# Where ScalarE and VectorE do the ternary weights' sums and conversion in a two-layer transformer kernel

**Profile.** One profiled execution on the slowest core, in us unless ns is written; L12 is line 12 of the kernel. 1 busy time (PEld: TensorE's weight loads), 2 busy tenths in 40 slices (PEclk: granted clock), 3 DMA queues, 4 the chain that ended last, 5 costly groups with the idle time before them and its releaser, 6 DMA issues.

```text
span 2816.4 us, 47218 instructions; the slowest of 8 cores (2802.4 to 2816.4 us)
## 1 busy us (share of the span) xinstructions
PE 2291.8 (81%) x16756; PEld 1278.1 (45%) x16756; DVE 960.0 (34%) x1832; ACT 1149.8 (41%) x1936; POOL 421.6 (15%) x561
## 2 busy tenths in 40 slices
PE   3168988998988875299955576999999999999996
PEld 2057878887877761144321122333333333333342
DVE  5302221666200007377645554333222222212210
ACT  3132322322413300286002323774677747787610
POOL 0212221111111111000001222111111111100101
PEclk9579999999999985599976577999999999999998
DMA  9859999999898985699875258567855687755665
GB/s 247 187 109 169 167 180 164 176 167 174 164 173 147 172 214 169 189 268 311 213 165 181 90 174 268 164 162 196 234 162 161 169 242 187 181 161 159 182 198 139
DMA packets 162080, 516.60 MB, mean 183 GB/s; under 512 B 38576, under 2 KB 46896, under 8 KB 150976
## 3 DMA queue, kind: packets, MB, share of 16 engines
q0 software_dynamic: 59920, 224.11, 42.7%
q1 hardware_dynamic: 101216, 287.35, 33.6%
q10 hardware_dynamic: 720, 2.13, 0.3%
HBM read 1104.98 MB, written 97.52 MB: 427 GB/s over the span
## 4 chain that ended last, share of the span: by engine, by line
PE 58%; DMA 22%; issue 8%; DVE 5%; ACT 4%; DVEq 1%; SPq 1%; POOL 1%; ACTq 0%; POOLq 0%
DMA ring<-L_W,ov_i 11%; PE p L1494 9%; PE p L1469 8%; PE p L804 8%; PE p L815 7%; PE p L1569 7%; PE p L1447 6%; DMA wbuf<-L_W 4%; PE p L1120 3%; DMA ring<-L_W 3%; ACT expT L1587 3%; PE p L1523 3%; PE p L1138 2%; DVE expT L1610 1%; DMA xs<-xslot 1%
## 5 line engine op out<-in xcount | busy, mean ns | idle before, releaser
L1587 ACT ACTIVATE expT<-p,shcol 128x1024 bf16<-128x1024 f32 (+5 forms) x704 | 642.3, 929 | 273.4 <-PE p L1447 261.3
L1469 PE MATMUL p<-expT,v_ext 128*65 128x512 bf16 (+5 forms) x1408 | 379.9, 353 | 94.1 <-DVE expT L1610 83.8
L804 PE MATMUL p<-xTs,ring 128*128 128x128 bf16 x6144 | 379.6, 226 | 58.1 <-DMA ring<-L_W,ov_i 44.0
L815 PE MATMUL p<-ring,hT 128*128 128x256 bf16 x3072 | 366.4, 281 | 56.9 <-DMA ring<-L_W,ov_i 41.2
L804 PEld LDWEIGHTS p<-xTs,ring 128*128 128x128 bf16 x6144 | 369.8, 102 | 68.7 <-issue 64.1
L1494 PE MATMUL p<-wst 128*128 128x512 bf16 x1152 | 351.9, 386 | 6.7 <-DMA wst<-hsp 6.7
L815 PEld LDWEIGHTS p<-ring,hT 128*128 128x128 bf16 x3072 | 306.2, 101 | 110.3 <-issue 64.7
L1447 PE MATMUL p<-qrot,krot 32*128 32x512 bf16 (+5 forms) x1408 | 251.4, 354 | 15.0 <-SPq L323 11.3
L899 ACT ACTIVATE hT<-p,b1x 128x128 bf16<-128x128 f32 x512 | 146.1, 368 | 260.5 <-PE p L804 260.0
L1569 PE MATMUL p<-xch,wst 128*128 128x512 bf16 x1024 | 240.4, 388 | 7.4 <-ACT hst L1596 6.8
L1469 PEld LDWEIGHTS p<-expT,v_ext 128*65 128x65 bf16 (+1 forms) x1408 | 131.4, 114 | 247.9 <-issue 193.2
(11 more groups left out here) (223 smaller groups left out, 1923.8 us busy)
## 6 DMA issues: line engine op xcount, KB each, us to landing
ring<-L_W POOLq DMA_DIRECT2D x64, 2048.0 KB
wst<-w2t_sc SPq DMA_DIRECT2D x112, 512.0 KB, 4.2
wring<-L_W SPq DMA_DIRECT2D x64, 512.0 KB, 11.3
wst<-w1t_sc SPq DMA_DIRECT2D x64, 512.0 KB, 4.8
wst<-hsp SPq DMA_DIRECT2D x112, 256.0 KB, 4.7
wst<-wo_sc SPq DMA_DIRECT2D x56, 512.0 KB, 5.1
wbuf<-L_W SPq DMA_DIRECT2D x32, 512.0 KB, 4.6
wbuf<-L_W POOLq DMA_DIRECT2D x32, 512.0 KB, 5.2
```

Source lines behind the costliest of these rows:

```text
L804: ins = e.matmul(bank[n % 2][:, f * 128:f * 128 + 128], lhsT=ring[:, sl, c0:c0 + 128], rhs=xTs[:, j, a, :], start=(a == 0), stop=(a == 7))
L815: ins = e.matmul(bank[2 + n % 2][:, 0:256], lhsT=hT[:, j, f, :], rhs=ring[:, sl, f * 256:f * 256 + 256], start=(f == 0), stop=(f == 31))
L1469: ins = e.matmul(ps[0:65, k * 512 + lo:k * 512 + 512], lhsT=v_ext[0:rows, j, 2 * hp + k, :], rhs=expT[0:rows, n % 3, k, lo:512], start=(j ...
L1587: e.activation(expT[0:rows, n % 3, :, lo:512], pp[n % 2][0:rows, :].rearrange("p (k q) -> p k q", k=2)[:, :, lo:512], ACT.Exp, bias=eps_sh ...
```

**Timings so far.**

| what | value |
| --- | --- |
| time, median of 3 (lowest to highest) | 2823.79 us (2819.03 to 2832.63) |
| the profiled execution: time, span | 2817.99 us, 2816.4 us |
| busy, share of the span: PE, VectorE, ScalarE, GpSimd | 81%, 34%, 41%, 15% |
| mean granted clock of TensorE | 0.900 |
| layer 1's layernorm, first Sqrt on ScalarE (L920) | 1104.4 us, after a table load at 1103.1 us |
| DMA engines busy, 1080 to 1100 us | 0.18 |
| first and last matmul of v (L1138) | 1317.2 us, 1491.9 us |
| first matmul of scores (L1447) | 1503.9 us |
| a sum tile on ScalarE: Abs, and reading the accumulator | 1048 ns, 191 ns |
| emptying PSUM for q on ScalarE (128x512) | 687 ns |

**Reference program.**

```python
def _L1_attn_ref(resid, W_Q, W_K, W_V, W_O, ...):        # D_MODEL 1024, 32 heads, D_QK 32, 64 values a head
    q = jnp.einsum('bsm,hmd->bshd', resid, W_Q) + b_Q     # k and v alike
    q = _apply_rotary(q, sin, cos, ROT_DIM)               # k alike
    scores = jnp.einsum('bqhd,bkhd->bhqk', q, k) / SCALE
    pattern = jax.nn.softmax(jnp.where(mask, scores, -jnp.inf), axis=-1)
    z = jnp.einsum('bhqk,bkhr->bqhr', pattern, v_g).reshape(b, s, N_OV, D_OV)
    return jnp.einsum('bqhd,hdm->bqm', z, W_O)

def _ternary(w):
    scale = jnp.maximum(jnp.mean(jnp.abs(w)), 1e-08)
    w_t = jnp.clip(jnp.round(w / scale), -1.0, 1.0)
    return w + jax.lax.stop_gradient(w_t - w)

def _L1_ffn_ref(x, W1, b1, W2, b2):                       # W1 4096 x 1024, W2 1024 x 4096
    h = jax.nn.gelu(jnp.einsum('bsd,fd->bsf', x, _ternary(W1)) + b1, approximate=False)
    return jnp.einsum('bsf,df->bsd', h, _ternary(W2)) + b2

x = L0_attn_x                                             # 8 x 2048 x 1024
xn = _layernorm(x)
x = x + _L0_attn_ref(xn, ...) + _L0_ffn_ref(xn, ...)      # layer 0: Taylor attention, 8 experts
xn = _layernorm(x)
x = x + _L1_attn_ref(xn, ...) + _L1_ffn_ref(xn, ...)      # layer 1
```

**Patch.** ScalarE sums 28 of the 64 tiles at layer 0's end, ahead of the first Sqrt, and 36 beside q and k, two tiles in three steps; it issues the loads itself, into four buffers. The first two `Wb` loads are issued behind the gathers of tiles 14 and 15. Sine and cosine are one bf16 array with one load. Beside v, ScalarE empties PSUM and VectorE only converts, 36 tiles (`ND`) with three buffers each way; the other 28 are converted in chunk 0's attention, between the masks, from six buffers that lie where `wst` lies, so the queue of SyncE issues the first FFN pieces behind them. Nothing is converted in chunk 0's FFN. The copy of `wof1` to `wo_sc` goes from the v stage to chunk 1, in 16 parts, and v's bias is loaded in two halves.

```diff
+    wsum = at("wsum", (128, 4, 1024), F32, qk_off)
+    wabs = at("wabs", (128, 2, 1024), BF16, xs_off)
+    redc = at("redc", (128, 2, 32), F32, temps_end + 704)
+    assert temps_end + 960 <= nc.sbuf_usable_end, temps_end
+    tot = at("tot", (128, 2), F32, base0 + 64 * KB + 256)
+    thr = at("thr", (128, 2), F32, base0 + 64 * KB + 288)
+    nthr = at("nthr", (128, 2), F32, base0 + 64 * KB + 320)
...
+    bv_r = put("bv_r", (1, 1024), BF16)
+    toutd = put("toutd", (128, 3, 1024), BF16)
     Wb = put("Wb", (128, 2, 8, 512), BF16)
-    bv_r = put("bv_r", (1, 2048), BF16)
-    bv_r_end = cur[0]
-
-    wring = at("wring", (128, 8, 1024), F32, baseA)
-    wabs = at("wabs", (128, 2, 1024), BF16, baseA + 32 * KB)
...
+    wbufd = at("wbufd", (128, 3, 1024), F32, baseV)
+    wbuf = at("wbuf", (128, 6, 1024), F32, base0 + 64 * KB + 512)
     cur[0] = baseV
-    wbuf = put("wbuf", (128, 2, 1024), F32)
-    tout = put("tout", (128, 2, 1024), BF16)
...
+            if t >= 14:
+                w = t - 14
+                e.dma_start(out=Wb[:, w, :, :], in_=wqk1[w]).then_inc(s_wb[w], 16)
...
+    def sum_load(e, i):
+        n = i // 2
+        e.dma_start(out=wsum[:, i % 4, :], in_=(w1_1, w2_1)[i % 2][:, n * 1024:n * 1024 + 1024]
+                    ).then_inc(s_ws[i % 4], 16)
+    def sum_tile(e, i):
+        e.wait_ge(s_ws[i % 4], 16 * (i // 4 + 1))
+        if i >= 2:
+            e.wait_ge(s_abs, i - 1)
+        e.activation(wabs[:, i % 2, :], wsum[:, i % 4, :], ACT.Abs,
+                     accum_out=redc[:, i % 2, i // 2:i // 2 + 1]).then_inc(s_abs, 1)
+        if 1 <= i and i + 3 < 64 and not 25 <= i < 28:
+            e.wait_ge(s_abs, i)
+            sum_load(e, i + 3)
...
+        e.wait_ge(s_wp[63 % 4], 16 * (63 // 4 + 1))
+        for i in range(4):
+            sum_load(e, i)
+        for i in range(28):
+            sum_tile(e, i)
         norm(0)
...
     def d_pool(e):
-        e.dma_start(out=b2r[:], in_=b2_1).then_inc(s_b2r, 16)
-        e.dma_start(out=sincos[:, 0, :], in_=sin_in).then_inc(s_sc, 16)
-        e.dma_start(out=sincos[:, 1, :], in_=cos_in).then_inc(s_sc, 16)
-        e.dma_start(out=bv_r[:], in_=bv1).then_inc(s_bv, 16)
+        e.dma_start(out=bv_r[:], in_=bv1[:, 0:1024]).then_inc(s_bv, 16)
         e.dma_start(out=krot[:, :, T:T + VKV], in_=vk1, allow_slow_non_contiguous=True
                     ).then_inc(s_vk, 16)
-        for w in range(8):
+        for w in range(2, 8):
             if 2 <= w < 6:
                 e.wait_ge(s_qkp, 16 * (w - 1))
+            if w == 6:
+                e.wait_ge(s_vz, 1)
+                e.dma_start(out=v_ext[0:VKV, NT, :, 0:64], in_=vv1).then_inc(s_vv, 16)
             if w >= 6:
                 e.wait_ge(s_vp, 16 * (w - 5))
+            if w == 7:
+                e.dma_start(out=bv_r[:], in_=bv1[:, 1024:2048]).then_inc(s_bv, 16)
             e.dma_start(out=Wb[:, w % 2, :, :], in_=wqk1[w]).then_inc(s_wb[w % 2], 16)
-        e.wait_ge(s_vz, 1)
-        e.dma_start(out=v_ext[0:VKV, NT, :, 0:64], in_=vv1).then_inc(s_vv, 16)
-        e.dma_start(out=wo_sc, in_=wof1).then_inc(s_wos, 16)
-
+    ND = 36
     def d_sync(e):
-        for i in range(64):
-            if i >= 8:
-                e.wait_ge(s_abs, i - 7)
-            n = i // 2
-            e.dma_start(out=wring[:, i % 8, :], in_=(w1_1, w2_1)[i % 2][:, n * 1024:n * 1024 + 1024]
-                        ).then_inc(s_ws[i % 8], 16)
+        def load(i):
+            n = i % 32
+            e.dma_start(out=wbufd[:, i % 3, :], in_=(w1_1, w2_1)[i // 32][:, n * 1024:n * 1024 + 1024]
+                        ).then_inc(s_tl[0][i % 3], 16)
+        e.dma_start(out=sincos[:].rearrange("p a t -> p (a t)"), in_=sc_in).then_inc(s_sc, 16)
         e.dma_start(out=xnsp, in_=xnT[:]).then_inc(s_xsp, 16)
         e.wait_ge(s_rot, 64)
-        tern_load(e, 0)
-        tern_load(e, 1)
...
+        for i in range(3):
+            load(i)
+        for i in range(ND):
+            n = i % 32
+            e.wait_ge(s_td, i + 1)
+            if i + 3 < ND:
+                load(i + 3)
+            e.dma_start(out=(w1t_sc, w2t_sc)[i // 32][:, n * 1024:n * 1024 + 1024], in_=toutd[:, i % 3, :]
+                        ).then_inc(s_ts[0][i % 3], 16)
+            if i == 8:
+                e.dma_start(out=qsp, in_=qrot[:, 1:4, :, :]).then_inc(s_qs, 16)
         e.wait_ge(s_xsp, 16)
         e.wait_ge(s_qs, 16)
-
-
...
+        for k in range(3):
+            e.wait_ge(s_ts[0][k], 16 * (ND // 3))
+    def below(e, m, dst, src):
+        e.tensor_scalar(out=dst, in0=src, scalar1=nthr[:, m:m + 1], scalar2=None, op0=OP.is_lt)
+    def ternary(e, m, dst, src):
+        e.drain()
+        e.scalar_tensor_tensor(out=dst, in0=src, scalar=thr[:, m:m + 1], in1=dst, op0=OP.is_gt,
+                               op1=OP.subtract).then_inc(s_td, 1)
...
             ins.then_inc(s_qkb, 1)
-            e.wait_ge(s_ws[p % 8], 16 * (p // 8 + 1))
-            if p >= 2:
-                e.wait_ge(s_abs, p - 1)
-            e.activation(wabs[:, p % 2, :], wring[:, p % 8, :], ACT.Abs,
-                         accum_out=redc[:, p % 2, p // 2:p // 2 + 1]).then_inc(s_abs, 1)
-        e.drain().then_inc(s_sums, 1)
+            if p == 0:
+                for i in range(28, 31):
+                    sum_load(e, i)
+            if 4 <= p < 58:
+                for i in range(28 + 2 * (p - 4) // 3, 28 + 2 * (p - 3) // 3):
+                    sum_tile(e, i)
+            if p == 58:
+                e.drain().then_inc(s_sums, 1)
+        for n in range(64):
+            w, i = 4 + n // 16, n % 16
+            e.wait_ge(s_vp, n + 1)
+            if n == 0:
+                e.wait_ge(s_vz, 1)
+            e.copy(v_ext[:, i, (w - 4) * 8:(w - 4) * 8 + 8, 0:64],
+                   bank[4 + n % 4].rearrange("p (h r) -> p h r", h=8)).then_inc(s_ve, 1)
...
         e.memset(v_ext[:, NT, :, 64:65], 1.0).then_inc(s_vz, 1)
-        for n in range(64):
-            w, i = 4 + n // 16, n % 16
...
+        e.wait_ge(s_totp, 1)
+        e.tensor_scalar(out=thr[:], in0=bank[0][:, 0:2], scalar1=1.0 / (1024 * 4096),
+                        scalar2=1e-8, op0=OP.mult, op1=OP.max)
+        e.drain()
+        e.tensor_scalar(out=nthr[:], in0=thr[:], scalar1=-0.5, scalar2=None, op0=OP.mult)
+        e.drain()
+        e.tensor_scalar(out=thr[:], in0=thr[:], scalar1=0.5, scalar2=None, op0=OP.mult)
+        e.drain()
+        for i in range(ND):
+            e.wait_ge(s_tl[0][i % 3], 16 * (i // 3 + 1))
+            if i >= 3:
+                e.wait_ge(s_ts[0][i % 3], 16 * (i // 3))
+            below(e, i // 32, toutd[:, i % 3, :], wbufd[:, i % 3, :])
+            ternary(e, i // 32, toutd[:, i % 3, :], wbufd[:, i % 3, :])
...
+        def convert():
+            for j in range(64 - ND + 6):
+                i = ND + j
+                if i < 64:
+                    n = i % 32
+                    if j >= 6:
+                        e.wait_ge(s_td, i - 5)
+                    e.dma_start(out=wbuf[:, j % 6, :], in_=(w1_1, w2_1)[i // 32][:, n * 1024:n * 1024 + 1024]
+                                ).then_inc(s_tl[1][j % 6], 16)
+                if j >= 6:
+                    i -= 6
+                    n = i % 32
+                    e.wait_ge(s_td, i + 1)
+                    e.dma_start(out=(w1t_sc, w2t_sc)[i // 32][:, n * 1024:n * 1024 + 1024],
+                                in_=tout[:, i % 2, :]).then_inc(s_ts[1][i % 2], 16)
         for i, p in enumerate(stream):
             if p[0] == "f" and p[2] == 0:
                 c = p[1]
                 if c == 0:
-                    for k in range(2):
-                        e.wait_ge(s_ts[0][k], 16 * 16)
+                    convert()
...
-        tern_load(e, 32)
-        tern_load(e, 33)
+        e.dma_start(out=b2r[:], in_=b2_1).then_inc(s_b2r, 16)
         for c in range(4):
             for hp in range(16):
+                if c == 1:
+                    e.dma_start(out=wo_sc[:, 1024 * hp:1024 * hp + 1024],
+                                in_=wof1[:, 1024 * hp:1024 * hp + 1024]).then_inc(s_wos, 16)
                 if c == 0:
                     if hp >= 1:
                         denominators(c, hp - 1)
-                    tern_store(e, 32 + hp)
-                    tern_load(e, 34 + hp)
...
+        def low(i):
+            j = i - ND
+            e.wait_ge(s_tl[1][j % 6], 16 * (j // 6 + 1))
+            if j >= 2:
+                e.wait_ge(s_ts[1][i % 2], 16 * (j // 2))
+            below(e, i // 32, tout[:, i % 2, :], wbuf[:, j % 6, :])
+        def high(i):
+            ternary(e, i // 32, tout[:, i % 2, :], wbuf[:, (i - ND) % 6, :])
         def choose(hp):
             e.tensor_copy(pick[:, hp % 2, :].rearrange("p (k r) -> p k r", k=2),
                           CBc("ident")[0:32, 2 * hp:2 * hp + 2].unsqueeze(2).broadcast_to([32, 2, 64])
         for c in range(4):
             for hp in range(16):
                 if c == 0:
-                    for j in range(steps_of[c]):
```

(75 more changed lines are left out.)

**Outcome.** New time over old: 0.9715, so faster.

The kernel after took 2742.18 and 2754.82 us in its undisturbed executions. Its ratio to the kernel before is 0.9715 (95% interval 0.9672 to 0.9759), which is 80 us of 2823.79 (68 to 93): faster. Two further executions, of 2857.65 and 2931.90 us, had one die at a lower clock and are left out, as such ones of the other kernels are.

A forecast was written before the change was run, and what follows sets the result against it. The prediction took PE to set the kernel's end, with PE waiting on other engines or DMA in four places. Savings of 15 + 46 + 12 + 38 = 111 us gave 2713 us, range 2680 to 2755.

The forecast's parts named there:

- 111 us had been summed: Whole kernel: savings of 15 at layer 1's start, 46 in v, 12 in attention and 38 in the FFN.
- v: 192 to 146 us: v stage: ScalarE evicts, 36 tiles fit on VectorE; 138 us for 64 steps plus 8, saving 46 us.
- Start of layer 1: net 15 us: Layer 1's start: about 20 us of PE's wait for Wb go, less 5 us of delay from sum tiles.
- the 20 us forecast: Layer 1's start: of PE's 28.67 us wait for Wb, only some 8 us for the sin/cos load remain.
- about fit: Before ScalarE's first Sqrt: 28 sum tiles (14.7 MB) about fit into idle ScalarE and DMA time.
- The allowance of 5 us: Layer 1's start: delay allowed for the 28 sum tiles ahead of ScalarE's first Sqrt, 5 us.
- q and k stay bound by PE: q and k: 0.69 us of eviction and two thirds of a 1.24 us sum tile fit in 1.94 us steps.
- Chunk 0's attention: 12 us less: Chunk 0's attention: VectorE's work becomes about 7.3 us a head pair with 1.75 woven tiles; 12 us saved.
- The forecast's 131 us: Chunk 0's attention before the change: 131 us, or 8.2 us a head pair, falling to 118 us.
- Chunk 0's FFN: 38 us less: Chunk 0's FFN: 111 us paced by ternary tiles; without them 38 us are saved.
- The 72 us forecast for after: Chunk 0's FFN after: 256 matmuls take 56 us; half-clock start and late first pieces add 16.

**Why the prediction was right, and where its terms were not.**

The main cause of the measured gain is the v stage, and in it a cause to which the prediction gave no term: the copy of the output weights from fp32 to bf16 within DRAM no longer runs beside v. From v's first matmul to the first scores the stage went from 190.1 to 147.1 us, 43 of the net 72 us between the two profiles. With the copy alone moved to chunk 1 and cut into 16 parts, the kernel before gained 30 us (ratio 0.9892, 0.9863 to 0.9920), and the stage fell from 190.1 to 149.9. With the copy alone put back, the kernel after lost 20 us of the stage (167.4); its ratio of 0.9765 (0.9746 to 0.9785) is not clear of the 0.9715 of the kernel after.

Point by point:

- **The time.** Forecast were 2713 us, 2680 to 2755, and faster with 0.95. It is faster, by 80 us (68 to 93), at 2742 and 2755 us: inside the range, at its upper end. 111 us had been summed. Of the 39 us that the two profiles fall short of this, 17 are the FFN's, 11 q and k's, 8 lie ahead of the change, and v and attention give 3 each; 4 come back at the start and the end. The good agreement of v and of the start is partly luck, as told below.
- **v: 192 to 146 us, because evictions no longer queue behind ternary tiles.** The size was right (43 us for 46), the reason was not: the forecast left out the copy and the barrier behind the tiles, so the right size is luck. Evictions did queue behind tiles (TensorE waited 34.3 us for them). With ScalarE emptying PSUM and nothing else changed, v's matmuls took 137 us instead of 177, but the pause to the scores grew from 13 to 43 us, since all engines meet behind the last tile: 30 of 40 us were given back, and the whole kernel shows no gain (1.0008, 0.9975 to 1.0040). What made that chain late were loads of 36 us under the copy, which lasted 53.3 us and whose queue held 81.7% of the DMA engines' time. Once the copy was gone, the change of engine was worth 11 us of the stage with the 36 tiles: with the emptying put back on VectorE it took 158.2 us instead of 147.1. The Trainium skill (DMA: Bandwidth & Descriptors, "Issuing engines are not separate DMA queues") says that DMAs of different engines run on the same 16 DMA engines and interleave; the trace agrees, at 18.1% left for SyncE's queue.
- **Start of layer 1: net 15 us.** The pause of 31.0 us fell to 1.6, more than the 20 us forecast; the wait for sine and cosine was hidden (with the sum loads left out VectorE still waited 10.9 us for them and q and k took 126.9 us). On ScalarE the 28 sum tiles did "about fit": on the slowest core the last starts at 1124.8 us, and the first Sqrt, at 1128.8, comes 46.3 us after the last expert matmul, as before. What failed is the price of their loads. The 14.7 MB start some 39 us ahead of that matmul, while the experts' last weights are still gathered: two gathers then took 10.6 and 9.6 us, and the last five expert items (an item is one block of an expert's weights with one group of its tokens) took 33.8 us instead of 23.8, but 27.3 with all sum loads but four left out. Output product to transposes took another 4.5. The allowance of 5 us was 14, and only since the pause fell by 29 and not by 20 is the net the 15 us of the forecast: luck.
- **q and k stay bound by PE.** This step failed. Busy times fitted (0.69 and two thirds of 1.24 us in 1.94), but ScalarE takes its work in order, and a sum tile whose load is late stands in front of the eviction that PE needs. ScalarE waited 13.7 us in five such waits on the slowest core and TensorE 11.2 us for the evictions behind them, and the stage grew from 127.7 to 138.9 us (by 8 us core by core). With 60 of the 64 sum loads left out it took 126.9, and the whole kernel some 16 us less than after. The Trainium skill (TensorE: Matmul & The Clock Gate, "Architectural detail: the array is 16× 32×32, not 1× 128×128") calls ScalarE and VectorE "strict FIFO"; the trace agrees, with these 13.7 us in front of evictions. The waits, of the kernel after from about 1185 to 1323 us (the last line was there without the sum loads too):

```profile
ACT wabs L891 <- DMA wsum<-L_W: 13.7, 5, 6.3
PE p L1138 <- ACT qb L1167: 8.5, 3, 5.3
PE p L1138 <- ACT qb L1170: 2.7, 3, 1.6
ACT qb L1167 <- DVE qrot L1201: 5.5, 3, 3.6
```

- **Chunk 0's attention: 12 us less.** It was 8.7. The forecast's 131 us began 10 us after the first scores; the stage is 141.2 before and 132.5 after, not 118. The direction of the reason holds: TensorE waited 61.9 us for masked tiles before and 47.2 after. The woven order and six load buffers matter: with two unwoven tiles a head pair and two buffers attention took 175.1 us, with 1.75 woven ones 132.5. These two were not tried apart.
- **Chunk 0's FFN: 38 us less.** The mechanism was right, the size not: 20.8. The forecast took the whole stretch from 1645 to 1756 us as FFN, 111 us, but its last matmul starts at 1732 on that core; the stage was 85.5 us. The 72 us forecast for after were 64.7. With its 16 tiles moved into attention and nothing else changed it fell to 64.2, so the tiles were the brake. They held it through GpSimd's queue: the stores of the FFN's result stood behind those of the tiles, and ScalarE waited 46.6 us for them.
- **Not the change's doing.** 8 us of the longer layer 0 lie ahead of any changed step. The kernels before with ScalarE emptying PSUM, or with the copy late, have the old code there and ended expert 7 at 956.9 and 957.7 us, beside 949.4 and 957.6 of before and after.

Open stays how the 43 us divide exactly: the copy is worth 36 to 40 us of the stage with all else old (149.9, against 190.1 and, in another profile with the old code there, 186.4) and 20 with all else new, so its gain overlaps with that of the rest, and the three buffers were never tried alone. Nor was the copy moved in one piece, or cut up beside v.

**What to carry to other kernels.**

Before work is moved off the engine that seems to hold a stage, follow what ends the stage at its barrier: here TensorE finished v 40 us earlier, waited 30 us longer, and the kernel showed no gain. When small loads turn slow for tens of microseconds, look for one large transfer on another queue, here a converting copy within DRAM, and move it to where nothing small waits (here it was also cut into 16 parts; which of the two counts was not tried). Work put into an in-order engine's spare time must have its data there already, or its wait lands on the critical eviction behind it.

**What the runs showed of the hardware.**

The copy of 4096 KB (fp32 to bf16, DRAM to DRAM, queue of GpSimd) took 53.3 us, and loads of 512 KB on SyncE's queue 36.1 us meanwhile, where 4.6 us was the median; cut into 16 parts of 256 KB in chunk 1 each part landed after 7.8 us (median), and from chunk 0's FFN to the end the kernel took 1077.6 us, where it took 1079.6 before; with the copy alone moved it took 1082.7. Layer 0 up to expert 7, where nearly all code is the same in every kernel, ended between 939.5 and 957.7 us in the eight profiles (medians of the cores). The two lowest, 939.5 and 941.6, are of one chip, where the kernel before was faster too (median 2810.8 us, against 2827.3 on the chip of the other four runs). A few us in a stage of some 1000 us say nothing of a change unless it is seen what changes inside it.
